# Another order of the work ahead of the loop, three Q chunks on GpSimd, and 12 unused products on TensorE

### What does this kernel compute?

```python
B, T, D = 128, 32, 256; H, G, HD = 8, 4, 32; BLOCK, WINDOW, NBLK = 16, 128, 257
x = x + einsum('bct,bcd->bdt', x, weights[cond])
q, k, v = x @ Wq.T, x @ Wk.T, x @ Wv.T          # 8 query heads, 4 key heads
q, k = rope(rms(q) * (1 + q_scale), pos), rope(rms(k) * (1 + k_scale), pos)   # pos = kv_len + t
blk, off = block_table[pos // BLOCK], pos % BLOCK
k_blocks[blk, :, off, :], v_blocks[blk, :, off, :] = k, v     # all sequences write into one cache
k_all, v_all = k_blocks[block_table], v_blocks[block_table]
scores = (q . k_all) * 256 ** -0.5, masked to pos - WINDOW < kpos <= pos
x = x + (softmax(scores) @ v_all) @ Wo.T
```

### What does the change do?

Slots of the page table that only the gathers need are looked up later, and the index work for the new rows comes first on VectorE. `put_rows` is cut into pieces that go between GpSimd's weight blocks. A page's keys and values come back in one transfer, all on one queue. Query chunks run in the order 0, 5, 1, 6, 2, 7, 3, 4; chunks 5, 6 and 7 are rotated on GpSimd, and VectorE only sums their squares. TensorE gets 12 products that nothing reads. In the loop's first tile the extremes of the scores come before a transpose. The diff, cut to its core:

```diff
-        KEY_CHUNKS = ((0, 8), (8, 16), (16, 24), (24, 28), (28, NT))
+        KEY_CHUNKS = ((0, 4), (4, 8), (8, 16), (16, 24), (24, 28), (28, NT))
+        Q_ORDER = (0, 5, 1, 6, 2, 7, 3, 4)
+        Q_ON_POOL = (5, 6, 7)
-        LAYS = tuple((kv, j) for kv in range(2) for j in ORDER)
+        LAYS = tuple((kv, j) for j in ORDER for kv in range(2))
...
+        def read_back(j):
+            return MERGE[j].rearrange("p (o c) -> p o c", o=BLOCK), pages[j]
...
+            sp.wait_ge(lhs_set, 1)
             for j in ORDER:
-                sp.dma_start(*read_back(j, 0)).then_inc(rows_back[0][j], 16)
-            for i, j in enumerate(ORDER):
+                sp.dma_start(*read_back(j)).then_inc(rows_back[j], 16)
+            for i, (kv, j) in enumerate(LAYS):
                 sp.wait_ge(laid, i + 1)
-                sp.dma_start(upd[0][P * j:P * (j + 1), :], BASE[j][0]).then_inc(upd_k_stored[j], 16)
+                sp.dma_start(upd[kv][P * j:P * (j + 1), :], BASE[j][kv]).then_inc((upd_k_stored, upd_v_stored)[kv][j], 16)
...
+            put_at = {4: (0, 2), 5: (2, 7), 6: (7, 12)}
             for q in range(8):
                 if q % 2 == 0:
                     add_eye(q // 2)
                 w_diag(q)
...
+                if q in put_at:
+                    put_rows(*put_at[q])
+            put_rows(12, 16)
...
+            get_base(2)
+            put_rows(16, NT)
+            def rotate_on_pool(n):
+
+                pool.wait_ge(q_squared, Q_AT[n] + 1)
+                for j in range(QN * n, QN * (n + 1)):
...
+                    pool.tensor_tensor(pa, q2, COS_Q[:, j, :].unsqueeze(1).to_broadcast([P, H, HD]), ALU.mult).then_inc(pool_step, 1)
+                    for half in range(2):
+                        pool.tensor_tensor(pb[:, :, HALF * half:HALF * (half + 1)], q2[:, :, HALF * (1 - half):HALF * (2 - half)],
+                                           SIN_Q[:, j, HALF * half:HALF * (half + 1)].unsqueeze(1).to_broadcast([P, H, HALF]),
+                                           ALU.mult).then_inc(pool_step, 1)
+                    pool.wait_ge(pool_step, 3 * (k + 1))
+                    pool.tensor_tensor(q2, pa, pb, ALU.add).then_inc(pool_rotated, 1)
...
+            rotate_on_pool(Q_ON_POOL[0])
+            pool.wait_ge(q_rstd, Q_AT[0] + 1)
             scale_q(0)
             scale_q(1)
             mask(0)
             mask(1)
+            rotate_on_pool(Q_ON_POOL[1])
             pool.wait_ge(idx_set, 2)
             pool.wait_ge(upd_k_stored[ORDER[0]], 16)
             gather_cache(0, *keys[:3])
-
-            for j in range(WR):
-                pool.wait_ge(upd_k_stored[j], 16)
-            gather_new(0, KG, k_in, upd[0])
             pool.wait_ge(upd_v_stored[ORDER[0]], 16)
             gather_cache(0, *values[:3])
             gather_cache(1, *keys[:3])
             gather_cache(1, *values[:3])
+            rotate_on_pool(Q_ON_POOL[2])
+
+            for j in range(WR):
+                pool.wait_ge(upd_k_stored[j], 16)
+            gather_new(0, KG, k_in, upd[0])
...
+            dve.wait_ge(tables_q, 4)
+            rotate_q(0)
+            only_sum_q(5)
+            dve.wait_ge(idx_ps, 1)
+            dve.tensor_copy(idx_cache, PS[6][:, 0:NG]).then_inc(idx_set, 1)
+            dve.tensor_copy(idx_upd, PS[6][:, NG:2 * NG]).then_inc(idx_set, 1)
+            rotate_q(1)
+            only_sum_q(6)
+            for i in range(2):
                 lay_back(i)
-            rotate_q(Q_FIRST)
-            for i in range(WR, 2 * WR):
+            rotate_q(2)
+            for i in range(2, 4):
                 lay_back(i)
-            for n in range(Q_FIRST + 1, QC):
-                rotate_q(n)
+            only_sum_q(7)
+            for i in range(4, 6):
+                lay_back(i)
+            rotate_q(3)
+            rotate_q(4)
...
+            def stay_busy(count):
+
+                for _ in range(count):
+                    pe.matmul(PS[6][:, :], ident, CST[:, 0:512], start=True, stop=True)
+
+            pe.wait_ge(idx_set, 2)
+            pe.wait_ge(q_rstd, QC - 1)
+            stay_busy(10)
+            pe.wait_ge(kt_set, 1)
+            stay_busy(2)
```

More of the change, by code:

```diff
@@ L123, in build @@
         ROWS = sb("rows", NW)[:, :]
-        small = sb("small", 600)
+        small = sb("small", 660)
         ints = sb("ints", 120, I32)
@@ L148, in build @@
         row_of, row_shifted, lost, rep_row, bits = cut(WR * BLOCK), cut(WR * BLOCK), cut(WR * BLOCK), cut(WR), cut(4)
-        assert used[0] <= 600
+        covered = cut(WR * BLOCK)
+        assert used[0] <= 660
         n_cols = [0]
@@ L187, in spare @@
             return Q[:, T * HD + at_:T * HD + at_ + n]
-        MATCHES = spare(0, SLOTS * NW)
+        MATCHES = spare(0, WR * NBLK)
         LATER = region(0, 5 * B)
@@ L193, in build @@
         COVER_B = ARENA[:, 1792:1792 + WR * BLOCK // 2].bitcast(BF16)
-        SAME = [region(2048 + NW * i, NW) for i in range(2)]
-        SAME_W = [region(2816 + NW * i, NW) for i in range(2)]
+        SAME = [region(23040 + NW * i, NW) for i in range(2)]
+        SAME_W = [region(23808 + NW * i, NW) for i in range(2)]
         LHS = [sb(f"lhs{i}", P)[:, :] for i in range(2)]
         LHS_TOK = sb("lhs_tok", P)[:, :]
+        PA, PB = (region(29696 + D * i, D) for i in range(2))
         KG = [region(8192, BW), region(20480, BW)]
@@ L249, in build @@
         q_done, q_kept = (sem(n) for n in ("q_done", "q_kept"))
+        matched = sem("matched")
         base_in = [sem(f"base_in{j}") for j in range(WR)]
-        rows_back = [[sem(f"{kv}_back{j}") for j in range(WR)] for kv in "kv"]
+        rows_back = [sem(f"rows_back{j}") for j in range(WR)]
+        pool_step, pool_rotated, cover_kept = (sem(n) for n in ("pool_step", "pool_rotated", "cover_kept"))
         laid = sem("laid")
@@ L265, in build @@
         y_sent = [sem(f"y_sent{i}") for i in range(2)]
-        KEY_CHUNKS = ((0, 8), (8, 16), (16, 24), (24, 28), (28, NT))
+        KEY_CHUNKS = ((0, 4), (4, 8), (8, 16), (16, 24), (24, 28), (28, NT))
         KC = len(KEY_CHUNKS)
-        KEY_STEPS = ((9, 18), (19, 25), (26, 30), (31, None))
+        KEY_STEPS = ((9, 10), (10, 12), (17, 20), (25, 28), (29, 30), (None, None))
         QC, QN = 8, NT // 8
-        Q_FIRST = 5
+        Q_ORDER = (0, 5, 1, 6, 2, 7, 3, 4)
+        Q_ON_POOL = (5, 6, 7)
+        Q_AT = [Q_ORDER.index(n) for n in range(QC)]
+        Q_TILES = [QN * n + k for n in Q_ORDER for k in range(QN)]
         def table_parts(cos_tab, sin_tab, g0):
@@ L386, in get_base, with put_rows @@
                                             bounds_check=CACHE - 1, oob_is_err=False).then_inc(base_in[j], 16)
-            def put_rows(n):
-                pool.wait_ge(k_scaled, n + 1)
-                for j in range(*KEY_CHUNKS[n]):
+            def put_rows(a, b):
+                for j in range(a, b):
+                    for n in range(KC):
+                        if j == KEY_CHUNKS[n][0]:
+                            pool.wait_ge(k_scaled, n + 1)
                     pool.indirect_dma_start(new_rows, bass.IndirectOffsetOnAxis(row_idx[:, j:j + 1], 0), ROW[:, j, :], None,
                                             bounds_check=NW * BLOCK - 1, oob_is_err=False).then_inc(rows_out, 16)
+            put_at = {4: (0, 2), 5: (2, 7), 6: (7, 12)}
             for q in range(8):
@@ L398, in _ @@
                 w_diag(q)
[L399 to L403, removed]
-                    pool.wait_ge(lhs_tok_set, 1)
[L405 to L410, removed]
@@ L411, in _ @@
-            for n in range(KC):
-                put_rows(n)
+                if q == 2:
+                    pool.wait_ge(base_set, 1)
+                    get_base(1)
+                if q == 3:
+                    pool.wait_ge(lhs_tok_set, 1)
+                    get_base(0)
+                if q == 4:
+                    pool.wait_ge(row_set, 1)
+                    pool.wait_ge(rows_filled, 16)
+                if q in put_at:
+                    put_rows(*put_at[q])
+            put_rows(12, 16)
@@ new lines, in _ @@
+            pool.wait_ge(kept_w, 4)
+            pool.wait_ge(tables_k, 4)
+            pool.wait_ge(tables_q, 4)
+            pool.wait_ge(matched, BACK)
+            get_base(2)
[3 more added lines that the diff above has]
+                for j in range(QN * n, QN * (n + 1)):
+                    k = Q_ON_POOL.index(n) * QN + j - QN * n
+                    q2 = q3[:, j, :].rearrange("p (h d) -> p h d", d=HD)
+                    pa, pb = (a.rearrange("p (h d) -> p h d", d=HD) for a in (PA, PB))
+                    if k:
+                        pool.wait_ge(pool_rotated, k)
+                    pool.tensor_tensor(pa, q2, COS_Q[:, j, :].unsqueeze(1).to_broadcast([P, H, HD]), ALU.mult).then_inc(pool_step, 1)
[5 more added lines that the diff above has]
+                    pool.tensor_tensor(q2, pa, pb, ALU.add).then_inc(pool_rotated, 1)
@@ L465, in _ @@
             gather_new(1, VG, v_in, upd[1])
```

(172 more changed lines are left out.)

16 lines of the change are left out of this document (1 added, 15 removed).

### What does the profiler show before the change?

The page is one execution under the profiler, slowest core; times in us unless marked ns, Lnnn a source line. Parts: engine busy times, 40 slices in busy tenths (PEclk is TensorE's granted clock), DMA queues, the critical chain, the costliest instruction groups (busy, mean ns, idle before and its releaser), DMA issues.

```text
span 432.6 us, 13047 instructions
## 1 busy us (share of the span) xinstructions
PE 342.9 (79%) x5032; PEld 261.8 (61%) x5032; DVE 345.5 (80%) x637; ACT 270.9 (63%) x869; POOL 222.6 (51%) x247
## 2 busy tenths in 40 slices
PE   0399989996041003599999999999999999999996
PEld 0177878875030001377777777777777777777774
DVE  3999976899225992866798999989898998989842
ACT  1357677645010120575788888888888887888882
POOL 1323388777800104544575767667575766756200
PEclk9999999999758555555999999999999999999998
DMA  5999396122599546322234342333334343342101
GB/s 172 270 428 323 114 379 240 50 78 78 156 290 354 185 175 230 124 72 70 78 105 141 101 133 85 114 126 118 118 89 132 100 128 99 104 143 68 48 25 38
DMA packets 39894, 63.61 MB, mean 147 GB/s; under 512 B 12827, under 2 KB 34235, under 8 KB 35424
## 3 DMA queue, kind: packets, MB, share of 16 engines
q0 software_dynamic: 11760, 33.16, 23.7%
q1 hardware_dynamic: 21376, 17.59, 13.0%
q10 hardware_dynamic: 6736, 12.58, 8.9%
HBM read 93.08 MB, written 21.50 MB: 265 GB/s over the span
## 4 chain that ended last, share of the span: by engine, by line
PE 56%; DVE 16%; DMA 10%; POOL 9%; issue 7%; SPq 1%; ACT 1%; POOLq 0%; DVEq 0%
PE bank L1080 16%; PE bank L1046 12%; PE bank L1058 8%; PE bank L1067 8%; PE bank L1090 8%; POOL new_rows L392 7%; DMA arena<-new_rows 5%; PE bank L1038 4%; DVE arena L697 2%; DMA arena<-in_v_blocks,ints 2%; POOL arena L384 1%; DMA arena<-updated_v,ints 1%; DMA consts<-in_consts 1%; DVE arena L594 1%; DVE arena L593 1%
## 5 line engine op out<-in xcount | busy, mean ns | idle before, releaser
L719 DVE STREAM_TRANSPOSE arena<-arena 128x1024 f32<-128x1024 f32 x64 | 120.8, 1890 | 9.5 <-DMA arena<-updated_v,ints 9.5
L896 ACT ACTIVATE arena<-bank,arena 128x176 f32<-128x176 f32 x256 | 99.7, 405 | 17.6 <-DVE arena L727 17.6
L727 DVE TENSOR_REDUCE arena<-bank 128x2 f32<-128x352 f32 x128 | 59.9, 507 | 29.6 <-PE bank L1046 29.6
L1080 PEld LDWEIGHTS bank<-arena 88*64 88x64 f32 x2048 | 67.2, 142 | 14.3 <-issue 10.8
L1080 PE MATMUL bank<-arena 88*64 88x32 f32 x2048 | 74.4, 227 | 0.8 <-DVE arena L742 0.2
L903 ACT ACTIVATE arena<-bank 88x512 f32<-88x512 f32 x128 | 69.0, 589 | 3.1 <-PE bank L1058 3.1
L440 POOL TENSOR_SCALAR arena<-consts,small 128x176 f32<-128x176 f32 x32 | 28.2, 881 | 67.9 <-PE bank L1046 67.8
L909 ACT ACTIVATE arena<-bank 88x512 f32<-88x512 f32 x64 | 38.0, 594 | 39.6 <-PE bank L1067 39.3
L1046 PE MATMUL bank<-arena 32*64 32x176 f32 x1024 | 57.2, 341 | 0.0
L896 ACT ACTIVATION_READ_ACCUMULATOR arena<-bank,arena 128x1 f32 x256 | 52.9, 207 | 0.0
L1067 PE MATMUL bank<-consts,arena 128*88 128x128 f32 x256 | 43.5, 296 | 7.8 <-DVE arena L719 7.7
(11 more groups left out here) (137 smaller groups left out, 530.2 us busy)
## 6 DMA issues: line engine op xcount, KB each, us to landing
x_res<-in_x SPq DMA_DIRECT2D x4, 1024.0 KB, 8.5
out<-arena SPq DMA_DIRECT2D x32, 128.0 KB, 1.7
arena<-new_rows SPq DMA_DIRECT2D x3, 1024.0 KB, 15.4
arena<-new_rows ACTq DMA_DIRECT2D x3, 1024.0 KB, 18.2
updated_k<-arena SPq DMA_DIRECT2D x3, 1024.0 KB, 9.8
updated_v<-arena ACTq DMA_DIRECT2D x3, 1024.0 KB, 6.1
consts<-in_consts SPq DMA_DIRECT2D x1, 885.5 KB, 5.0
l_rows<-q_rows SPq DMA_DIRECT2D x1, 512.0 KB, 3.0
```

The lines of the kernel that those rows point to most:

```text
L719: dve.transpose(turned[p][:, cols].rearrange("p (g k o) -> p g o k", g=G // 2, o=BLOCK), buf[p][:, cols].rearrange("p (g o d) -> p g o d", ...
L727: ins = dve.tensor_reduce(NMAX[m][:, 2 * r:2 * r + 2], S_PS[2 * c_ + r][:, 0:2 * KEYS].rearrange("p (y k) -> p y k", k=KEYS), AX.X, ALU.min)
L896: ins = act.activation(PR[c_][:, u, :], S_PS[2 * c_ + r][:, KEYS * y:KEYS * (y + 1)], ACT.Exp, bias=NMAX[m][:, u:u + 1], scale=-1.0, accum ...
L1080: ins = pe.matmul(O_PS[c_][64 * x:64 * (x + 1), 64 * y + HD * r:64 * y + HD * (r + 1)], PT[m % 4][0:CH, at_:at_ + 64], VR[n2][0:CH, from_: ...
```

### What were the times without the change?

| what | value |
|---|---|
| time, median of 3 runs | 434.22 us (433.54 to 434.35) |
| profiled execution: time, span | 434.47 us, 432.6 us |
| busy: TensorE, VectorE, ScalarE, GpSimd | 342.9, 345.5, 270.9, 222.6 us |
| Q's 64 products of 256 columns (L1024), 2 records each | 31.0 us, 403 ns a record on the mean |
| mean granted clock of TensorE | 0.898 |

### Did it help?

The kernel now needs 2.0% more time.

| | before | after |
|---|---|---|
| time, median | 434.29 us (fastest 433.54) | 443.04 us (440.28 to 444.94) |
| ratio after / before | | 1.0203, 95% interval 1.0131 to 1.0274 |
| profiled execution: time, span | 434.47 us, 432.6 us | 440.28 us, 438.5 us |
| GpSimd busy | 222.6 us | 268.5 us |
| last tile of rows issued by GpSimd | 110.73 us | 106.44 us |

The kernel became about 2% slower. Some executions of most kernels here ran at a lower granted clock and took 2 to 7% longer (462.84 us of the kernel before, 438 to 441 us in four of the eight with the three chunks back on VectorE), and the times compared are those of the others.

What follows compares the result with a forecast made beforehand. The prediction took one chain ahead of the loop, and TensorE inside it starting at half clock, as the limits. Loop start 19 us earlier and clock gain 8 us: 434 - 19 - 8 = 407 us, range 396 to 420.

Steps and rivals of the forecast that it cites:

- The rows end earlier: Ahead of the loop: GpSimd's last row tile is issued at an estimated 97 us, 14 us earlier.
- Read-back, laying and storing by page: Wait up to V's transposes at 174.3 us: keys and values handled together save an estimated 12 us.
- The rotations: GpSimd ahead of the loop: 27 us for twelve tiles, mostly hidden, but holding the gathers until about 135 us.
- The unused products: TensorE ahead of the loop: 12 products end near 155 us, 9 us later than the keys alone would allow.
- A clock gain of 8 us from the products: TensorE in the loop: half clock costs 11 us; products ahead win back 6 to 8, a gain of 8.
- The slower side: Ahead of the loop: rotations contend with VectorE, hold last gathers; products and loop's opening at half clock; 440 us, chance 0.04.

### Why was the prediction wrong?

The forecast was 407 us in a range of 396 to 420; the kernel took 443.04 us, 2% over the kernel before. The main cause is the rotation of three Q chunks on GpSimd. GpSimd works in order, the gathers that open the loop stand behind the rotations, and VectorE's copies stalled it there. With the rotations given back to VectorE alone the kernel took 424.3 us, with the unused products also gone 420.0 to 421.0 us, 3.5% under the kernel before.

- **The rows end earlier, forecast 14 us (97 us): wrong in size, 4 us.** The last tile was issued at 106.44 us instead of 110.73. The forecast took it that the tiles would go out between the weight blocks as fast as these allowed. But GpSimd's queue from the first tile to the end of the last is 54.5 us long even without a stop, as it ran with the fill of the row buffer issued later, and the first tile went out at 47.39 us. On top of that GpSimd waited 4.9 us for TensorE, which stood still because the output weights took 31.5 us to land instead of 5.6. In other kernels with the same early fill this wait was 5.9 to 10.1 us and the last tile went out at 107.8 to 110.7 us, so even the 4 us are not a steady gain. Issuing the fill later took the wait away but held the first tile until 51.71 us, and the last tile moved by only 1.65 us.
- **Read-back, laying and storing by page, forecast 12 us: right.** The last store was issued at 139.75 us, 17 us before the last one of the kernel before, of which 4 came from the earlier rows. With GpSimd's rotations and the products gone, the rows ended 1.5 us earlier than in the kernel before and the first extremes of the scores came at 160.39 us instead of 176.05, so about 14 us reached the loop. That kernel measured 420.0 us, ratio 0.965 (0.952 to 0.978).
- **The rotations, forecast 27 us of GpSimd's time, mostly hidden, gathers at about 135 us: the step that failed.** Their own length was nearly right: a chunk of four tiles took 9.7 us where nothing disturbed it, 29 us for three. But they were not hidden, and two things were left out of the sum. They began at 108 us instead of 97, 11 us late. And GpSimd was held up by VectorE, which the sum put at nothing: the two scalings and two masks took 16.5 us (117.65 to 134.14) where the kernel before took 6.0 us, and the second chunk 19.3 us instead of 9.7, together 20 us. So the first gather of an updated page left at 168.47 us, and all the lead of the rows and stores was used up. With the rotations on VectorE it left at 148.75 us. With VectorE's predicated copies cut to a sixteenth and the rotations still on GpSimd, the stalled instructions had their usual lengths (1.28 us instead of 5.48 for the two scalings), GpSimd's stretch from the rows to the gather went from 60.5 to 46.9 us, and the kernel took 427 to 431 us. What is left of the stalls there, about 7 us over the undisturbed sum of 40 us, lies beside VectorE's other two-input operations; it was not isolated.
- **The unused products, forecast 9 us on the chain: wrong in size, 2 us.** Ten of the twelve ended near 156 us, long before the keys came; only the last two were on the chain. Without the products, and with GpSimd still rotating, the time was the same (440.6 to 443.2 us). Where they follow closely they cost more, 3 to 4 us: 424.3 us with them against 420.0 to 421.0 without, the rotations being on VectorE.
- **A clock gain of 8 us from the products: none.** They did lift the clock to 1.00, but TensorE was idle from 156 to 175 us and it was 0.50 again. With the rotations on VectorE the products ran up to the first scores, and even then the clock fell to half within the loop's first tiles, in which TensorE waited for VectorE, and stayed there for about 27 us.
- **The slower side.** The forecast named nearly this case, rotations that contend with VectorE and hold the gathers, products at half clock on the chain and a loop that still opens at half clock, at 440 us, and gave it a chance of 0.04. The mechanism was right but for the products, of which only two were on the chain; the chance was not. The 440 us were not added up from anything, so that they lie 3 us from the measured time is in part luck. GpSimd's share in the chain could have been added up: 97 + 27 + 6 + 5 = 135 us (rows, rotations, scalings and masks, gathers) leaves nothing for a stall. The row that gave the price, 0.62 us for 256 columns at 174.57 us, ran beside a transpose of VectorE and not beside its copies. The trace of the kernel before has a milder stall to read: a GpSimd product of 512 columns took 1.26 us at the least and 1.95 us at 34.31 us, where a two-input operation of VectorE was running as it began.

The Trainium skill, in "SBUF — State Buffer", section "Who interferes with whom", says that a VectorE instruction with two SBUF inputs contends with a GpSimd instruction that reads SBUF, and that the port pair they share is an exclusive lock; of VectorE's two-port modes it says that whoever issues first keeps the pair for the whole instruction and the other blocks. The trace agrees: beside each pair of predicated copies, mask and data in SBUF, a GpSimd group that began after them ends within 0.3 to 0.6 us of the copies' end (123.13 against 122.70 us). The section does not name predicated copies; that they block GpSimd is what this trace shows.

### What carries over to other kernels?

Moving work from a busy engine to an idle one shortens nothing if the idle engine's queue holds, behind that work, the transfers the next stage waits for: add up its queue to those transfers before moving anything. GpSimd's lengths measured beside a waiting VectorE do not hold beside a copying one, here by a factor of 4 to 6 for single groups. Unused products that lift TensorE's clock bought nothing here: once they ended 19 us before the loop, and once they reached it, but its first tiles left TensorE waiting and the clock fell again. Whether they pay ahead of a stage that keeps TensorE busy was not tested.

### What did the runs show of the hardware?

- VectorE's predicated copies of 2,048 columns (2.3 to 2.6 us each) held GpSimd's elementwise instructions to their end: 5.48 us for two scalings that otherwise take 1.20. VectorE is slowed too: its rotation's half products took 2.07 us a pair beside GpSimd's rotations, and 1.28 us at the same place with GpSimd's rotations gone.
- TensorE's records filled 15.00 of 15 us of the loop (175 to 190 us, products placed up to the loop) while the granted clock stayed at 0.50. In the kernel after and in that one it rose to 1.00 just behind the first product of the output projection (209.09 and 191.83 us); why it rose there was not tested.
- Indirect transfers cost GpSimd 1.3 us each to issue at the least, back to back: the 32 tiles of the kernel before took 47.3 us of its queue (64.45 to 111.71 us), 1.5 us each on the mean.
